# One ring of six tiles for the intermediate rows, and five graphs on chip in place of four

### What does this kernel compute?

```python
def leaky_attention(e, adj): return softmax(where(adj > 0, leaky_relu(e, 0.2), -big), axis=-1)
# layer 0: one head, additive scores
h = x @ W; e = (h @ a1)[:, :, None] + (h @ a2)[:, None, :]
x = layernorm(x + elu(leaky_attention(e, adj) @ h))
# layer 1: 8 heads of 32, then a feed-forward part with its own two norms
t = softmax(where(adj > 0, q @ k.T / sqrt(32), -1e9)) @ v
y = layernorm(x + t) * g1 + b1
y = layernorm(y + relu(y @ w1 + fb1) @ w2 + fb2) * g2 + b2
x = layernorm(x + y)
# layer 2: 4 heads of 64, additive scores, elu
x = layernorm(x + elu(heads(leaky_attention(e_src + e_dst, adj) @ q)))
# layer 3: one head, scores (x W1)(x W2)^T, relu
x = layernorm(x + relu(leaky_attention((x @ W1) @ (x @ W2).T, adj) @ (x @ W3)))
```

### Which lines change?

SLOTS goes from 4 to 5, and LEAD from 135 to 111. The tiles za and zb of the slots (eight in all) become one ring of six tiles, z. Each use of a tile is an entry of its own: a0, b0, q, a1, b1, a2, b2, a3 and b3, opened by the task that first writes it and closed by the last that reads it, so that a graph holds between none and a few. The store of the output holds b3. The wait for the store of the graph that had the slot before becomes a wait for the entry's earlier use, and slots are held by xcur alone, whose reload waits for the last sum as before. The tile far becomes a ring of two. The scheduler learns to count several openings of one ring by one task. The setup's staging areas move to other tiles. No computation changes. Cut:

```diff
-    SLOTS = 4
+    SLOTS = 5
...
-             "stack": 1, "ones": 1, "xt": 3, "qk": 1, "proj": 2, "val": 3}
+             "stack": 1, "ones": 1, "xt": 3, "qk": 1, "proj": 2, "val": 3, "z": 6, "far": 2}
-    LEAD = 135
+    LEAD = 111
...
-        done = [("store", old)] if old >= 0 else []
+        done = [("ap", old, 3, p) for p in range(HALF)] if old >= 0 else []
...
                 held = [("spread", (g, 0, 0))]
+            elif kind == "s2":
+                held = [("far", (g,))]
             elif kind in VALUES.values():
                 task(("hid_hi", g, n), 0.6, [("job_hi", *key)], opens=[("proj", (g, "f"))])
-                task(("hid_lo", g, n), 1.2, [("hid_hi", g, n)])
+                task(("hid_lo", g, n), 1.23, [("hid_hi", g, n)], closes=[("z", (g, "a1"))])
             elif kind == "q":
-                task(("job_lo", *key), 0.61, [("job", *key)], closes=[entry])
+                task(("job_lo", *key), 0.61, [("job", *key)], opens=[("z", (g, "q"))], closes=[entry])
                 task(("q_hi", g, n), 0.52, [("job_lo", *key)], opens=[("qk", (g,))])
-                task(("q_lo", g, n), 1.2, [("q_hi", g, n)])
+                task(("q_lo", g, n), 1.24, [("q_hi", g, n)], closes=[("z", (g, "q"))])
             elif kind == "v":
...
-                         closes=[("bank", ("bc", g, h))])
+                         closes=[("bank", ("bc", g, h)), ("far", (g,))])
...
-            task(("dp", g, j), 0.38, [("rp", g, j)], closes=[bank])
+            task(("dp", g, j), 0.38, [("rp", g, j)], opens=[("z", (g, "a1"))], closes=[bank])
...
-                task(("ap", g, which, p), 1.02, [("rs", g, which)])
+                task(("ap", g, which, p), 1.02, [("rs", g, which)], opens=[("z", (g, "b3"))] if which == 3 else [],
+                     closes=[("z", (g, {0: "a0", 2: "a2", 3: "a3", "out": "b1"}[which]))] if which in (0, 2, 3, "out") else [])
...
-                    task(("fo", g, layer, p), {0: 1.45, 3: 0.72}[layer], [("rc", g, layer, p)] + done, closes=[entry])
+                    task(("fo", g, layer, p), {0: 1.45, 3: 0.72}[layer], [("rc", g, layer, p)] + done,
+                         opens=[("z", (g, "a0")), ("z", (g, "b0"))] if layer == 0 else [("z", (g, "a3"))], closes=[entry])
-                    task(("dv", g, layer, p), 0.61, [("rc", g, layer, p)], closes=[entry])
+                    task(("dv", g, layer, p), 0.61, [("rc", g, layer, p)], opens=[("z", (g, "a2"))], closes=[entry])
-                    task(("em", g, layer, p), 0.65, [("fo", g, layer, p)])
+                    task(("em", g, layer, p), 0.65, [("fo", g, layer, p)], closes=[("z", (g, "b0"))])
-                    task(("el", g, p), 0.53, [("dv", g, layer, p)])
+                    task(("el", g, p), 0.53, [("dv", g, layer, p)], opens=[("z", (g, "b2"))])
-                    task(("es", g, p), 0.9, [("em", g, layer, p)])
+                    task(("es", g, p), 0.9, [("em", g, layer, p)], closes=[("z", (g, "b2"))])
...
-            task(("gain", g, p), 1.27, [("ap", g, 1, p)])
+            task(("gain", g, p), 1.27, [("ap", g, 1, p)], opens=[("z", (g, "b1"))])
...
-        task(("store", g), 0.4, halves("ap", 3), lands=3.0)
+        task(("store", g), 0.4, halves("ap", 3), closes=[("z", (g, "b3"))], lands=3.0)
...
+                    wanted = {}
+                        wanted[name] = wanted.get(name, 0) + 1
-                            fits = fits and taken[group] < BANKS[group]
-                        fits = fits and min(e[0] for e in entries[name]) <= now + 1e-9
+                            fits = fits and taken[group] + wanted[name] <= BANKS[group]
+                        fits = fits and sum(e[0] <= now + 1e-9 for e in entries[name]) >= wanted[name]
...
-        za = [sb(f"za{s}", [P, NB, C]) for s in S2]
-        zb = [sb(f"zb{s}", [P, NB, C]) for s in S2]
+        z_r = [sb(f"z{i}", [P, NB, C]) for i in range(POOLS["z"])]
-        far = [sb(f"far{s}", [64, N], f16) for s in S2]
+        far_r = [sb(f"far{i}", [64, N], f16) for i in range(POOLS["far"])]
...
+        def z(g, use):
+            return z_r[entry("z", g, use)]
+
+        def far(g):
+            return far_r[entry("far", g)]
+
...
+        def z_free(was):
+
+            g, use = was
+            if use in ("a0", "a2", "a3", "b1"):
+                return applied.last((g, {"a0": 0, "a2": 2, "a3": 3, "b1": "out"}[use], p) for p in range(HALF))
+            if use == "q":
+                return query_lo.last((g, n) for n in range(CT))
+            if use == "a1":
+                return hidden_lo.last((g, n) for n in range(2))
+            if use == "b0":
+                return elu_max.last((g, 0, p) for p in range(HALF))
+            return elu_sum.last((g, p) for p in range(HALF)) if use == "b2" else stored(g)
+
...
                         sp.wait_ge(*added.last((g - SLOTS, 3, p) for p in range(HALF)))
-                    elif g:
+                    elif g in (1, 2, 3):
                         sp.wait_ge(setup_dve, 3)
...
-                    eng.dma_start(out[g].rearrange("(b p) c -> p b c", p=P), zb[s][:]).then_inc(out_stored[s], 16)
+                    eng.dma_start(out[g].rearrange("(b p) c -> p b c", p=P), z(g, "b3")[:]).then_inc(out_stored[s], 16)
...
-                    nc.gpsimd.tensor_tensor(zb[s][:, pair(p), :], zb[s][:, pair(p), :], row("g2"),
+                    nc.gpsimd.tensor_tensor(z(g, "b1")[:, pair(p), :], z(g, "b1")[:, pair(p), :], row("g2"),
...
-                        ins = nc.scalar.activation(far[s][:], bank[0:64, :], ACT.Copy, scale=1.0 / WSCALE)
+                        was = prior("far", g)
+                        if was is not None:
+                            act.wait_ge(*broadcast_done.last((*was, h) for h in range(HEADS[2])))
+                        ins = nc.scalar.activation(far(g)[:], bank[0:64, :], ACT.Copy, scale=1.0 / WSCALE)
...
                     act.wait_ge(*recip_done.at(g, layer, p))
-                    if layer == 0 and g >= SLOTS:
-                        act.wait_ge(*stored(g - SLOTS))
+                    for use in ("a0", "b0") if layer == 0 else ("a3",):
+                        was = prior("z", g, use)
+                        if was is not None:
+                            act.wait_ge(*z_free(was))
                     bank = bank_ps[entry("bank", "acc", g, layer, p)]
                         by = rinv[s][:, b, COLUMN[layer]:COLUMN[layer] + 1]
-                        ins = nc.scalar.activation(za[s][:, b, :], acc, ACT.Relu, scale=by)
+                        ins = nc.scalar.activation(z(g, f"a{layer}")[:, b, :], acc, ACT.Relu, scale=by)
                         if layer == 0:
-                            ins = nc.scalar.activation(zb[s][:, b, :], acc, ACT.Exp, scale=by)
+                            ins = nc.scalar.activation(z(g, "b0")[:, b, :], acc, ACT.Exp, scale=by)
                     ins.then_inc(scaled.sem, 1)
                     act.wait_ge(*divided.at(g, 2, p))
-                    nc.scalar.activation(zb[s][:, pair(p), :], za[s][:, pair(p), :], ACT.Exp).then_inc(elu_exp.sem, 1)
+                    was = prior("z", g, "b2")
+                    if was is not None:
+                        act.wait_ge(*z_free(was))
+                    nc.scalar.activation(z(g, "b2")[:, pair(p), :], z(g, "a2")[:, pair(p), :], ACT.Exp).then_inc(elu_exp.sem, 1)
                 else:
                     act.wait_ge(*norm_done.at(g, which))
+                    if which == 3:
+                        was = prior("z", g, "b3")
+                        if was is not None:
+                            act.wait_ge(*z_free(was))
+                    src = z(g, NORM_SRC[which])
+                    dst = z(g, NORM_DST[which]) if which in NORM_DST else xcur[s]
                     for b in (2 * p, 2 * p + 1):
-                        ins = nc.scalar.activation(NORM_DST[which][s][:, b, :], NORM_SRC[which][s][:, b, :], ACT.Identity,
+                        ins = nc.scalar.activation(dst[:, b, :], src[:, b, :], ACT.Identity,
                                                    bias=offset[s][:, b:b + 1], scale=scale[s][:, b:b + 1])
...
                         dve.wait_ge(*dense_done.at(g, job, n))
-                        nc.vector.scalar_tensor_tensor(out=flat(za[s][:, pair(n), :]), in0=bank, scalar=QK_SCALE / WSCALE,
+                        was = prior("z", g, "q")
+                        if was is not None:
+                            dve.wait_ge(*z_free(was))
+                        nc.vector.scalar_tensor_tensor(out=flat(z(g, "q")[:, pair(n), :]), in0=bank, scalar=QK_SCALE / WSCALE,
                                                        in1=some_row[:], op0=ALU.mult, op1=ALU.mult).then_inc(dense_lo.sem, 1)
                         dve.wait_ge(*skip_done.at(g, n))
-                        dst, other, factor, op = flat(zb[s][:, pair(n), :]), flat(zb[s][:, pair(n), :]), 1.0, ALU.add
+                        dst, other, factor, op = flat(z(g, "b1")[:, pair(n), :]), flat(z(g, "b1")[:, pair(n), :]), 1.0, ALU.add
```

(68 more changed lines are left out.)

### Where does the old version spend its time?

How to read it: one execution, slowest core, us unless ns; L and a number is a source line. 1 busy time by engine, 2 the same in 40 slices (tenths; PEclk the granted TensorE clock), 3 DMA queues, 4 the chain that set the end, 5 groups by cost and what they waited for, 6 DMA issues and landing times. The chain is left out here.

```text
span 3637.8 us, 72222 instructions
## 1 busy us (share of the span) xinstructions
PE 3305.5 (91%) x24624; PEld 1758.0 (48%) x24624; DVE 2823.0 (78%) x7804; ACT 2747.5 (76%) x5825; POOL 2055.5 (57%) x2186
## 2 busy tenths in 40 slices
PE   3999999999999999999999999999999999999965
PEld 3444554455454554554445454445554454555433
DVE  6677878877778887787888778887777887778755
ACT  2577767788777788777788877788877787877765
POOL 1255656556556565665565556565655655555554
PEclk8999999999999999999999999999999999999987
DMA  3223335443335544334544334444344544433434
GB/s 92 47 62 71 77 73 99 91 85 70 79 77 97 97 88 80 73 77 85 100 88 94 64 66 87 98 89 84 71 78 79 99 94 91 69 71 78 79 64 82
DMA packets 877889, 295.14 MB, mean 81 GB/s; under 512 B 819792, under 2 KB 856400, under 8 KB 877520
## 3 DMA queue, kind: packets, MB, share of 16 engines
q1 hardware_dynamic: 877520, 290.52, 41.6%
HBM read 21.43 MB, written 16.78 MB: 11 GB/s over the span
## 5 line engine op out<-in xcount | busy, mean ns | idle before, releaser
L738 POOL TENSOR_TENSOR split_r<-prob_r,split_r 128x512 f16<-128x512 f32 x768 | 905.7, 1185 | 993.8 <-DVE split_r L1112 993.8
L1320 PE MATMUL bank_ps<-val_r,trans_r 128*128 128x64 f16 (+1 forms) x9216 | 656.0, 224 | 111.5 <-DMA trans_r<-split_r 110.2
L1078 DVE CUSTOM_DVE_ANT_0 unused<-bank_ps,neg_mask 128x512 bf16<-128x512 f32 x1024 | 669.6, 680 | 77.8 <-PE bank_ps L1255 71.7
L905 ACT ACTIVATE prob_r<-bank_ps 128x512 f32<-128x512 f32 x1024 | 580.7, 605 | 167.7 <-PE bank_ps L1272 140.0
L1320 PEld LDWEIGHTS bank_ps<-val_r,trans_r 128*128 128x128 f16 x9216 | 525.7, 100 | 365.2 <-DMA trans_r<-split_r 163.1
L883 ACT ACTIVATE prob_r<-masked_r,low_r 128x512 f32<-128x512 f32 x768 | 551.6, 720 | 108.8 <-DVE low_r L1067 95.3
L1280 PE MATMUL bank_ps<-prob_r,value_ones 128*33 128x512 f32 (+1 forms) x2048 | 582.0, 613 | 3.1 <-ACT prob_r L905 3.1
L1067 DVE CUSTOM_DVE_ANT_0 masked_r<-bank_ps,neg_mask 128x512 f32<-128x512 f32 x768 | 512.2, 682 | 65.2 <-ACT bank_ps L871 50.5
L1112 DVE CAST split_r<-prob_r 128x512 f16<-128x512 f32 x768 | 461.5, 608 | 81.1 <-ACT prob_r L883 77.3
L871 ACT ACTIVATE bank_ps<-spread_r,near 128x512 f32<-128x512 f32 x640 | 431.1, 689 | 18.6 <-DVE low L1078 9.1
L1271 PE MATMUL bank_ps<-stack 98*128 98x512 f16 x1024 | 402.6, 393 | 19.3 <-DVE low_r L1067 14.9
(11 more groups left out here) (146 smaller groups left out, 5357.4 us busy)
## 6 DMA issues: line engine op xcount, KB each, us to landing
stack<-qk SPq DMA_DIRECT2D x384, 128.0 KB, 2.5
xcur<-in_x_dram SPq DMA_DIRECT2D x32, 512.0 KB, 4.3
out_dram<-zb SPq DMA_DIRECT2D x32, 512.0 KB, 3.6
trans_r<-split_r SPq DMA_TRANSPOSE x768, 3.2
stack<-low_rows SPq DMA_DIRECT2D x128, 4.0 KB
zb<-in_L_gnn_W_dram SPq DMA_DIRECT2D x4, 256.0 KB, 5.4
qk<-in_adj_dram SPq DMA_DIRECT2D x1, 1024.0 KB, 9.1
xcur<-in_L_gnn_w_qkv_dram SPq DMA_DIRECT2D x3, 256.0 KB, 3.9
```

The costliest lines, as they stand in the source:

```text
L738: nc.gpsimd.tensor_tensor(split_r[:, j, 1, :], prob_r[:, i, :], split_r[:, j, 0, :], ALU.subtract).then_inc(lo_done.sem, 1)
L905: nc.scalar.activation(prob_r[:, entry("prob", "pt", g, *key), :], bank_ps[entry("bank", "u", g, *key)][:], ACT.Exp).then_inc(exp_done.sem, 1)
L1078: nc.vector.tensor_tensor_reduce(out=unused[:, nth % 2, :], in0=bank_ps[entry("bank", "sq", g, t, b, h)][:], in1=neg_mask[:, b, :], scale= ...
L1320: ins = nc.tensor.matmul(bank[:, at:at + width], trans_r[:, i, pp, jb, :], val(g, layer)[:, vp, jb, cols], start=(n == 0), stop=(n == len( ...
```

### How fast was the old version?

| | before |
|---|---|
| median of three runs | 3663.49 us (3650.88 to 3664.92) |
| profiled execution | 3639.94 us, span 3637.8 us |
| TensorE (PE) busy | 3305.5 us, 91% |
| VectorE (DVE) busy | 2823.0 us, 78% |
| ScalarE (ACT) busy | 2747.5 us, 76% |
| GpSimd (POOL) busy | 2055.5 us, 57% |
| mean granted TensorE clock | 0.957 |

### Did it help?

The edit saved 4.6% of the run time.

The kernel after takes 3489.92 us (median, 3489.20 to 3492.86) against 3661.47 us of before on the same chip (3650.88 to 3664.92): a ratio of 0.954 (95% interval 0.952 to 0.956), 171.6 us or 4.6% faster. Forecast were 3621 us, in a range of 3565 to 3672 us.

What follows compares the result with a forecast made beforehand. TensorE was taken to bound the kernel. From 3663 us, 35 us of steady idle time and 7 us at the end were taken off, 42 us in all, giving 3621 us, range 3565 to 3672 us.

Steps and rivals of the forecast that it cites:

- TensorE bounds the kernel and gets no less work: Steady stretch, 1300 to 1800 us: TensorE is busy 94% at clock 0.97; the change adds and removes no matmul.
- A fifth of the 175 us of steady idle time is credited: Steady stretch, some 3150 us: a fifth graph fills part of TensorE's waits, chiefly for transposed tiles, saving 35 us.
- TensorE's busy time is taken as fixed: Whole kernel: the change can remove only TensorE's idle time; the 0.97 clock has no term in the sum.
- Slots and spacing are credited one by one: A fifth graph to draw from is credited 35 us of steady idle time, closer graphs 7 us at the end.
- The end gains 7 us, the ring costs nothing: Last 188 us: closer graphs save 7 of 73.7 us idle; six shared tiles replacing eight add nothing.
- The other side, tiles and single buffers run out, 3700 us: Steady stretch: long-held tiles run out, layer 1's single buffers serialize five graphs, idle grows; 3700 us; slower 0.14.

### Why was the prediction wrong?

The direction was right, the size was not: a gain of 42 us was forecast, about 172 us were measured.

**Main cause.** With five slots and a spacing of 111 the scheduler's fixed orders leave TensorE 3.0% idle in the steady stretch instead of 5.8%, in short waits (mostly up to 1.6 us), and the granted clock stays at 1.00 instead of 0.97. Idle time in the span fell by 98 us, the work lost to the lower clock in the steady stretch (TensorE's busy time times what the clock lacked of 1) from 68 to 1.4 us. What is shown is that it is the particular order, not one of the parts: the ring with four graphs at the old spacing took 3700 us, five graphs at the old spacing 3755 us, four at the new spacing 4004 us, and five at spacings of 105 and 117 took 3645 and 3597 us, all against 3490 us.

**A forecast that was not used.** Each kernel file holds its scheduler, which gives the length that it planned by the assumed durations. Run alone, it plans 3424 us for before and 3283 us for after, 141 us less; for the other five 3433, 3523, 3735, 3399 and 3396 us, in the order of the sentence above. That ranks all seven as they were measured, with 201 to 269 us between plan and measurement, so most of what parts these kernels stood in the plan before any of them ran; the prediction took the distance between graphs from the plan and not its length.

**TensorE bounds the kernel and gets no less work.** Right; the matmul count is the same.

**A fifth of the 175 us of steady idle time is credited.** This term was mis-sized: in the steady stretch idle time went from 175 us (300 to 3300 us) to 87 us (300 to 3150 us), by half. The reason given, that a transpose still lands after 3.2 us in unchanged buffers and in-order queues, was true and did not limit the gain: the wait for transposed tiles fell from 72 to 26 us because the order put other work there (shown by the rows of waits, not by a run that changes only this).

**TensorE's busy time is taken as fixed.** This is the step that failed outright. The steady clock of 0.97 was quoted and left out of the sum. The rows of before held it: six matmuls took 2.62 us after a stop of 1.74 us, and 1.46 us at full clock. With one wait of 2.4 us put back into each graph of the kernel after, it slowed by 68 us, of which some 39 us are idle time and 23 us work at the lower clock. The Trainium skill (TensorE: Matmul & The Clock Gate, "What's actually happening") says that the gate follows how busy TensorE has been; the granted clock here agrees, 0.83 in the 10 us with that stop and 1.00 in a whole 500 us of after. The share of the clock in the measured gain is read from windows of the traces; filling 63 waits of the old kernel with useless matmuls lifted its clock only from 0.974 to 0.981 and gained nothing, so no run isolated it there. The nearest to it is five graphs at a spacing of 105 with its longest wait taken out: idle for 5.2% of the steady stretch, little less than the 5.8% of before, but in waits of up to 1.6 us and at a clock of 1.00, it took 3581 us, 75 us less than before.

**Slots and spacing are credited one by one.** They act only together. A spacing of 111 lengthens a graph's life, from its first projection to its last value product, from about 411 to 477 us; with four slots that slows the kernel by 9.5%, with five it starts a graph every 103.5 us (108.2 before). A fifth slot at the old spacing makes the starts ragged, 31 to 181 us apart, and costs 2.7%.

**The end gains 7 us, the ring costs nothing.** The idle time of the last 188 us fell by 4.6 us (73.7 to 69.1), near enough. The ring did cost: with four graphs at the old spacing it was 1.2% slower than before.

**The other side, tiles and single buffers run out, 3700 us.** It did not come at 111; none of the three largest waits of TensorE in the steady stretch is for one of the six tiles, and a window of 500 us holds 3698 matmuls instead of 3592. Times of 3645 to 3755 us did come at other spacings. No run changed the number of tiles; the scheduler alone plans the same 3283 us with 7, 8 or 20 tiles as with six, so in the plan at 111 they do not run short.

**What stays open.** Why the orders of 105 and 117 are so much worse than that of 111. The plan itself has them 116 and 113 us longer, of 155 and 107 us measured; how the spacing leads to that was not traced. One place stands out in the traces, the turn of the low parts on TensorE (four small matmuls that transpose 16 columns split off by VectorE): it is the largest wait with 105 (121 us, 26 times) and with 117 (60 us, 23 times), and comes to 2.6 us with 111. In the order of 105 VectorE's split of 16 columns stands ahead of the row splits that ScalarE waits for, and TensorE stops 4.65 us in each graph. Taking that stop out gained 64 of the 155 us between 105 and 111; the rest was not traced, and no run took the wait out of 117.

### What carries over to other kernels?

Where a list scheduler fixes the order of every engine, a change of slots or priorities gives a new order, and its effect is not the sum of what each number does: time the neighbouring values (here 105, 111 and 117 gave 3645, 3490 and 3597 us) before giving the credit to the idea. Ask the scheduler for its planned length first: here it ranked all seven settings as they were measured, and had 141 of the 172 us. In a pipeline that repeats per item, look for the one stop that comes back in every period, follow it back over the engines, and compare the actual length of the task at its root with the planned one. Price a stop of TensorE as the wait and the slow matmuls behind it, both from rows.

### What did the runs show of the hardware?

VectorE's split of the low parts works on 128x16 elements, and its three operations have medians of 0.17 to 0.18 us with 105. In the stop of 4.65 us in the order of 105 (from 1450 us on) they took 1.23, 1.07 and 1.19 us, and each ended 0.03 us after an operation of GpSimd. POOL's timeline of that stretch:

```profile
1447.72 2.67 POOL L784 TENSOR_TENSOR z<-z,xcur 128x512 f32<-128x512 f32 x2 [2.50 <-DVE z L1149]
1450.36 1.15 POOL L762 TENSOR_TENSOR split_r<-prob_r,split_r 128x512 f16<-128x512 f32 x1
1451.47 1.26 POOL L800 TENSOR_TENSOR xcur<-xcur,row_b 128x512 f32<-128x512 f32 x1
```

GpSimd's ends are 1450.39, 1451.51 and 1452.73 us, VectorE's 1450.42, 1451.53 and 1452.76 us. The Trainium skill (SBUF — State Buffer, "Who interferes with whom") has VectorE and GpSimd share a pair of ports under an exclusive lock; these rows agree. A small VectorE operation on the way of a stop can cost seven times its usual length. How often that happens hangs on the order: of the 192 operations of the split in a run, 88 took over 0.8 us with 105 (each of them ended 0.03 us after one of GpSimd), 68 with 117 and 9 with 111.

Score matmuls that use 32 of the 128 rows run beside each other: a group of three took 0.39 us in before (at 1458.42 us), one alone 0.39 us in after (at 1500.59 us). The order of after puts other work between more of them: 734 of the 1024 stand alone instead of 488, and together they keep TensorE busy for 341.8 us instead of 301.7 us. Part of that runs beside the matmul behind, which starts 0.31 us after a lone one (1500.90 us in after); counted from each start to the next start they take 287 us instead of 265 us. Some 22 us are what the new order gave back.
